# A transformer layer on one core: the weighing of one tile placed directly ahead of the scores of the next

### Which function is being tuned?

```python
xn = layernorm(x)                                   # (8, 1024, 512)
q, k, v = split(xn @ W_qkv + b_qkv)                 # each (B, N, 16 heads, 32)
q = q * 32 ** -0.5
k = softmax(k, axis=-1)
attn = einsum('bnhd,bngd->bnhg', q, k)              # 16 x 16 for each token
out = einsum('bnhg,bngd->bnhd', attn, v)
ffn = ternary_linear(gelu(ternary_linear(xn, w_up)), w_down)   # 512 -> 2048 -> 512
return x + out + ffn
```

### What was edited?

In the steps of the tiles, `weigh` moves ahead of `scores` and takes the tile before: in step n TensorE now does `weigh(n - 2)` and `scores(n - 1)` back to back. `weigh(2)` goes to the second half of the group, in front of `scores(3)`; `weigh(3)` stays where it was. A group thus has five runs of small products (one of 128, three of 256, one of 128) in place of eight of 128. On VectorE `out_turn` and `add_x` follow one step later, and those of tile 2 move behind the group's last mask.

```diff
@@ -351,14 +351,14 @@
                         pe.wait_ge(wt_out, 32)
                     if n or not begun:
                         project(s, n, 0, 1)
+                    if n >= 2:
+                        weigh(s, n - 2)
                     if n >= 1:
                         scores(s, n - 1)
                     if n or not begun:
                         up(s, 4 * n)
                         project(s, n, 1, 0)
                         up(s, 4 * n + 1)
-                    if n >= 1:
-                        weigh(s, n - 1)
                     project(s, n, 2, 2)
                     up(s, 4 * n + 2)
                     up(s, 4 * n + 3)
@@ -368,6 +368,7 @@
                     for g in range(PAIRS):
                         down(s, i, g)
                         if i == 0 and g == 1:
+                            weigh(s, 2)
                             scores(s, 3)
                         if i == 0 and g == 5:
                             turn_sums(s)
@@ -637,23 +638,25 @@
                     q_turn(s, n)
                     k_turn(s, n)
                     h_parts(s, 2 * n)
-                    if n >= 1:
-                        out_turn(s, n - 1)
+                    if n >= 2:
+                        out_turn(s, n - 2)
                     v_first(s, n)
                     v_turn(s, n)
                     h_squares(s, 2 * n)
-                    if n >= 1:
-                        add_x(s, n - 1)
+                    if n >= 2:
+                        add_x(s, n - 2)
 
                 h_parts(s, 7)
                 h_squares(s, 7)
                 if more:
                     ln_stats(s + 1, 0)
                 mask(s, 3)
+                out_turn(s, 2)
                 if more:
                     ln_stats(s + 1, 1)
                     ln_var(s + 1)
                 sum_squares(s)
+                add_x(s, 2)
                 if more:
                     ln_scale(s + 1)
                     proj_gains(s + 1)
```

### What does the profiler show before the change?

One profiled execution on the slowest core, in us unless ns is written; L12 is line 12 of the kernel. 1 busy time (PEld: TensorE's weight loads), 2 busy tenths in 40 slices (PEclk: granted clock), 3 DMA queues, 4 the chain that ended last, 5 costly groups with the idle time before them and its releaser, 6 DMA issues.

```text
span 1648.2 us, 54026 instructions
## 1 busy us (share of the span) xinstructions
PE 1605.8 (97%) x23616; PEld 817.6 (50%) x23616; DVE 1050.8 (64%) x1738; ACT 779.6 (47%) x944; POOL 346.0 (21%) x286
## 2 busy tenths in 40 slices
PE   0999999999999999999999999999999999999999
PEld 0655554545545455554545545455554554545454
DVE  6874765747567474774747667475774747657473
ACT  4853645536354452635536354452635536354451
POOL 2112130221312122121221312122121221312120
PEclk9999999999999999999999999999999999999999
DMA  8000000000010000000000010000000000010000
GB/s 324 2 28 27 28 15 21 22 27 28 21 34 2 27 28 27 27 15 15 28 27 28 21 34 2 27 28 28 27 9 21 27 27 28 15 40 2 27 3 27
DMA packets 21285, 49.31 MB, mean 30 GB/s; under 512 B 1488, under 2 KB 1488, under 8 KB 20560
## 3 DMA queue, kind: packets, MB, share of 16 engines
q1 hardware_dynamic: 21072, 45.88, 7.7%
HBM read 29.10 MB, written 16.78 MB: 28 GB/s over the span
## 4 chain that ended last, share of the span: by engine, by line
PE 97%; issue 1%; DVE 1%; ACT 0%; DMA 0%; POOL 0%; DVEq 0%
PE proj L278 30%; PE ud L295 27%; PE ud L334 27%; PE ov L318 5%; PE sc L307 5%; PE tp L265 2%; PE ud L344 0%; PE tp L252 0%; DMA x_next<-in_L_attn_x_dram 0%; ACT wdT L740 0%; DVE xf L514 0%; DVE parts L414 0%; PE sc L252 0%; PE ov L252 0%; DVE stats L472 0%
## 5 line engine op out<-in xcount | busy, mean ns | idle before, releaser
L278 PE MATMUL proj<-wq,xT 128*128 128x512 f16 x2304 | 530.8, 380 | 20.0 <-issue 19.8
L295 PE MATMUL ud<-xT,wuT 128*128 128x512 f16 x2048 | 473.9, 379 | 0.8 <-ACT region L766 0.8
L334 PE MATMUL ud<-wdT,region 128*128 128x512 f16 x2048 | 462.6, 379 | 0.0
L278 PEld LDWEIGHTS proj<-wq,xT 128*128 128x128 f16 x2304 | 221.1, 98 | 284.9 <-issue 26.2
L888 POOL TENSOR_TENSOR region<-region 128x512 f32<-128x512 f32 x112 | 160.3, 1431 | 811.9 <-DVE region L589 811.9
L766 ACT ACTIVATE region<-ud 128x512 f32<-128x512 f32 x256 | 152.7, 597 | 340.1 <-PE ud L295 339.4
L295 PEld LDWEIGHTS ud<-xT,wuT 128*128 128x128 f16 x2048 | 196.3, 98 | 232.9 <-ACT region L766 1.3
L334 PEld LDWEIGHTS ud<-wdT,region 128*128 128x128 f16 x2048 | 195.3, 98 | 217.6
L582 DVE SCALAR_TENSOR_TENSOR region<-region 128x1024 f16<-128x1024 f32 x128 | 156.9, 1226 | 188.4 <-ACT region L779 188.3
L624 DVE SCALAR_TENSOR_TENSOR region<-ud,hn,region 128x512 f32<-128x512 f32 x64 | 48.0, 750 | 247.2 <-PE ud L334 246.7
L520 DVE SCALAR_TENSOR_TENSOR region<-proj,ln,bias 128x512 f32<-128x512 f32 x192 | 141.7, 738 | 88.4 <-PE proj L278 88.3
(11 more groups left out here) (101 smaller groups left out, 1200.7 us busy)
## 6 DMA issues: line engine op xcount, KB each, us to landing
x_next<-in_L_attn_x_dram SPq DMA_DIRECT2D x16, 1024.0 KB, 5.2
out_dram<-region SPq DMA_DIRECT2D x64, 256.0 KB, 2.0
region<-in_L_ffn_w_up_dram SPq DMA_DIRECT2D x4, 1024.0 KB, 17.5
region<-in_L_ffn_w_down_dram SPq DMA_DIRECT2D x4, 1024.0 KB, 14.8
region<-in_L_attn_W_qkv_dram SPq DMA_DIRECT2D x4, 768.0 KB, 8.9
bias<-in_L_attn_b_qkv_dram SPq DMA_DIRECT2D x1, 768.0 KB, 12.0
```

What stands on the lines that cost most here:

```text
L278: last = pe.matmul(proj[n % 2][:], xT[:, part, c, i * P:(i + 1) * P], wq16[:, wpart, c, col * C:(col + 1) * C], start=(k == 0), stop=(k == ...
L295: last = pe.matmul(ud[f % 2][:], wuT[:, c, f * P:(f + 1) * P], xT[:, part, c, :], start=(c == 0 and part == 0), stop=(c == CC - 1 and part ...
L334: last = pe.matmul(ud[i % 2][:], hT[:, part, f, i * P:(i + 1) * P], wdT[:, f, :], start=(f == 0 and part == 0), stop=(f == FC - 1 and part ...
```

### How long did it take before?

| what | value |
|---|---|
| time, median of 3 (lowest to highest) | 1650.67 us (1649.95 to 1651.09) |
| profiled execution, its own time | 1650.12 us |
| span of the profiled execution | 1648.2 us |
| TensorE (PE) busy | 1605.8 us, 97% |
| VectorE (DVE) busy | 1050.8 us, 64% |
| ScalarE (ACT) busy | 779.6 us, 47% |
| GpSimd (POOL) busy | 346.0 us, 21% |
| chain that ended last, share of TensorE | 97% |
| granted TensorE clock | 1.00 |

### What did the forecast say?

TensorE was taken to bound the kernel: 48 boundary pairs at 0.22 us save 10.6 us, less 1.4 us at the joints, leaving 9.2 us (0.6%) and a forecast of 1641.5 us, between 1638.5 and 1647.5.

### Did it help?

The kernel now needs 7.1% more time.

The changed kernel takes 1766.53 us (1759.97 to 1776.85), the kernel before 1650.57 us on the same chip: a ratio of 1.071, with a 95% interval of 1.066 to 1.076. It is 7% slower, where 0.6% faster was forecast.

The account below looks back on a forecast made before the run.

Parts of the forecast that it names:

- TensorE sets the end: TensorE, whole span: holds nearly all of it, so time its order saves is saved in full unless a new wait appears.
- A run costs 0.22 us beyond its products: TensorE, small products: going in costs 0.10 us, coming out about 0.12 us; 48 boundary pairs removed, 10.6 us.
- the joint almost nothing (0.03 us): TensorE, between weighing and scores: passing the scores' waits with few products queued costs 0.03 us each, 1.4 us.
- 9.2 us: TensorE, whole kernel: net saving, 10.6 us for 48 boundary pairs less 1.4 us at the joints, 0.6%.
- VectorE's longer chain leaves 0.4 us of slack: Next group's first normalised tile: chain about 1.4 us later, TensorE 1.1 us back, slack 0.7 us falls to about 0.4.
- The strongest way to a slower kernel: Chain 2.1 us later, TensorE not put back: 1.4 us wait in 15 groups, 21 us, 1662 us; slower overall 0.05.

### Why was the prediction wrong?

The main cause: TensorE ran out of instructions. Its program reaches it in blocks of 256 instructions. One run of 128 small products uses up 256 of them in 1.1 us, and the wide products around it leave time for the next block. The change puts two such runs back to back three times in a group. Joined, they use up 512 instructions in 2.2 us, and TensorE stops at the border of a block, by about 2 us in two of a group's three joined runs and by less in the third: with all, 75 us more idle time. After many of these stops the clock stood at 1.2 GHz for some microseconds; TensorE was busy 51.6 us longer with the same work, and a mean granted clock of 0.972 over 1775 us alone makes 50 us of it. Together that is the 126.9 us by which the profiled execution became longer.

What shows it: every stop inside a run of small products ended 2.2 to 2.7 us after a transfer of 16 KB of instructions had started, and 1.2 to 1.6 us after it had ended. With 64 products added in the preparation, and nothing edited in the groups, the stops moved by 64 products, and one grew from 0.4 to 2.2 us. With the small products made 2.9 times as long, at the same number of instructions, they were gone and the clock was 1.00 throughout. With half of the small products left out they were gone as well, and 16384 instructions fewer took 64 transfers fewer, 256 to a transfer.

The Trainium skill, "Runtime: NRT & Kernel Launch", section "Instruction fetch mechanics", says that instructions are brought in blocks of 256, the next one while the current one is worked off; the traces agree: the stops lie on borders of 256 instructions, and a transfer of 16 KB carries 256. The same section holds that this is hidden because instructions are issued more slowly than they come. Here a weight load and a product went out each 8.4 ns in the joined runs, and it was not hidden.

Point by point:

- "TensorE sets the end, so time saved in its order is saved in full." True of the kernel before, where it was busy for 97% of the span, but the condition, that no new wait appears, failed. The prediction looked for new waits on the other engines only and took TensorE's own supply of instructions for free. This is the step that failed. The trace of before held the warning in its numbers: 128 products 8.6 ns apart are 256 instructions in 1.1 us, where 128 wide ones take 27.6 us.
- "A run costs 0.22 us beyond its products, and the joint almost nothing (0.03 us)." The first half held: about 0.10 us going in and 0.12 us out. The second was wrong: with half of the small products left out, a run of 64 took 0.72 us until the scores started and 0.67 us until wide products started. A joint thus costs 0.05 us more than the way out and spares only the 0.10 us of the way in: some 0.05 us saved, not 0.19 us. Over 48 joints that is 2 to 3 us and not 9.2 us, an estimate from these rows. Even without the stops the forecast of 1641.5 us was out of reach.
- "VectorE's longer chain leaves 0.4 us of slack, and no wait arises." In the changed kernel it made no wait, but the stops hid it. With twelve wide products put between the two runs, the same order on VectorE and next to no stops, TensorE turned the next group's first tile 0.18 us late on average, 2.6 us over 15 groups. So the slack was used up and a little more. The last scores of the group stand four wide products later there than in the changed kernel, so what the wait would be in exactly its order is not shown. With half of the small products left out TensorE came sooner, and the waits on this chain were 13.5 us on the sum of squares and 11 us on the turned tiles.
- "The strongest way to a slower kernel is that VectorE's chain ends up later, 1662 us." The kernel did get slower, but not that way: TensorE waited for VectorE no longer than before, and the measured time is more than 100 us above this.
- The clock was not considered, since it was 1.00 throughout before. It fell behind stops: with eight wide products between the two runs, and the stops 0.7 us at most, it was 1.00 again and the kernel took 1670.1 us.

How long a block takes can be read where TensorE stopped at two borders in a row, so that nothing was queued ahead: the second stop ended 3.4 to 4.0 us after the first had (13 such pairs in the changed kernel, the one with eight wide products in the joint and the one with 64 products added). In the third joined run of one group TensorE went on at 876.11 and again at 879.80 us, 3.69 us apart; the transfer of the block started at 877.23 and ended at 878.45. With twelve wide products in the joint two borders are about 3.8 us apart, and TensorE mostly passed without a stop.

What stays open: what fills the 1.2 to 1.6 us between the end of a transfer and TensorE's next instruction, why the clock fell behind some stops of 2 us and not behind others, and whether a single run of 128 would stop too if a block began exactly with it; no run here places one so.

### What carries over to other kernels?

Before small products are put together, count the instructions per microsecond: a stretch that uses up a block of 256 in less than 3.4 to 4.0 us can stop on the supply of instructions, even where every engine and semaphore is in order. Small products are better spread between wide ones, which hide the supply; here twelve wide ones between two runs of 128 were nearly enough, and eight were not. A wait that the profile ascribes to "issue", in the middle of a run without semaphores and at the same instruction in each turn of a loop, is the sign of it; the instruction queue's transfer records, 2.2 to 2.7 us ahead of its end, confirm it.

### What did the hardware show beyond that?

- Where a program's blocks begin decides how large a stop is. In the second joined run of a group the stop was 0.3 to 0.6 us, and 64 products in the preparation made it about 2 us; a change far away can move time in this way.
- Behind one idle stretch of 1.88 us the granted clock stood at 0.50, and 16 wide products then took 4.68 us instead of 3.45 us; behind one of 2.13 us it stood at 1.00. The Trainium skill, "TensorE: Matmul & The Clock Gate", section "Part 1: The HAM clock gate (the "warmup" mystery)", describes the two levels of 1.2 and 2.4 GHz and says that activity releases the throttle; the rows agree on both.
- Passing from one run of small products into another, in another bank of PSUM, cost 0.18 us, where passing out to wide products cost 0.13 us. Which of the two, the semaphores or the change of bank, makes it up was not tested.
